# Quantising by two ScalarE passes and transposing by the DMA crossbar in the feed-forward stage

## What was changed

Quantising moves from VectorE to ScalarE, in two passes: one multiplies by the scale and adds 1536 into float16, the other takes 1536 off into bfloat16. SyncE then issues a transposing DMA for each quarter, from `q2b` to `q2T`. The eight TensorE transposes and their evictions go. TensorE now issues all four quarters of f1 before f2. ScalarE's GELUs and squares of the next tile stand between the quantising passes, the junk output of the square moves to the slots of `hp`, and `sums` waits for the square in place of the GELU. Stores of the output go out behind the transposes of the next tile.

```diff
     q2 = [at(f"q2{i}", [128, HID], F16, rT + 8192 * i) for i in range(2)]
+    q2b = [at(f"q2b{i}", [128, HID], BF16, rT + 8192 * i) for i in range(2)]
-    sqt = at("sqt", [128, E], BF16, rT + 28672)
+    sqj = [at(f"sqj{i}", [128, E], BF16, rK + 8192 + 4096 * i) for i in range(2)]
...
+            for t in range(NTIL):
+                for i in range(4):
+                    e.wait_ge(sem["qs_act"], 4 * t + i + 1)
+                    if t > 0:
+                        e.wait_ge(sem["f2_pe"], 4 * (t - 1) + i + 1)
+                    e.dma_start_transpose(bass.AP(q2T, i * 1024, [[HID, 128], [128, 8], [1, 128]]),
+                                          q2b[t % 2][:, i * 1024:(i + 1) * 1024]).then_inc(sem[f"d_q{i}"], 16)
+                if t > 0:
+                    store(t - 1)
+            store(NTIL - 1)
...
             def f2(t, k):
-                e.wait_ge(sem["te_act"], N_T2[t] + k + 1)
+                if k % 2 == 0:
+                    e.wait_ge(sem[f"d_q{k // 2}"], 16 * (t + 1))
...
             for t in range(NTIL):
                 if t + 1 < NTIL:
-                    for i in range(3):
+                    for i in range(4):
                         f1(t + 1, i)
-                t2(t, 0)
-                t2(t, 1)
-                if t + 1 < NTIL:
-                    f1(t + 1, 3)
                 for k in range(8):
                     f2(t, k)
-                    if k < 6:
-                        t2(t, k + 2)
-                    elif k == 6 and t + 2 < NTIL:
+                    if k == 6 and t + 2 < NTIL:
                         t1(t + 2, 0)
                         t1(t + 2, 1)
...
-            def t2(t, k):
-                untransposed(q2T[:, k * 512:(k + 1) * 512])
+            def rounded(t, i):
+                e.wait_ge(sem["sc_dve"], t + 1)
+                e.activation(q2[t % 2][:, i * 1024:(i + 1) * 1024], gt[t % 2][:, i * 1024:(i + 1) * 1024], AF.Identity,
+                             bias=MAGIC, scale=col(QI + t % 2)).then_inc(sem["qm_act"], 1)
+            def shifted(t, i):
+                e.wait_ge(sem["qm_act"], 4 * t + i + 1)
+                e.activation(q2b[t % 2][:, i * 1024:(i + 1) * 1024], q2[t % 2][:, i * 1024:(i + 1) * 1024], AF.Identity,
+                             bias=-MAGIC, scale=1.0).then_inc(sem["qs_act"], 1)
...
-                t2(t, 0)
-                t2(t, 1)
+                rounded(t, 0)
+                rounded(t, 1)
+                shifted(t, 0)
+                shifted(t, 1)
+                if more and t > 0:
+                    gelu(t + 1, 0)
+                rounded(t, 2)
+                if more and t > 0:
+                    square(t + 1, 0)
+                rounded(t, 3)
+                if more and t > 0:
+                    gelu(t + 1, 1)
+                shifted(t, 2)
+                if more and t > 0:
+                    square(t + 1, 1)
+                shifted(t, 3)
                 if more:
                     gelu(t + 1, 2)
                     square(t + 1, 2)
                     gelu(t + 1, 3)
-                t2(t, 2)
-                if more:
                     square(t + 1, 3)
-                for k in range(3, 8):
-                    t2(t, k)
...
                 if n >= 2:
-                    e.wait_ge(sem["g_act"], n - 1)
+                    e.wait_ge(sem["sq_act"], n - 1)
...
-                mine(e.reciprocal(col(G1 + 10), col(G1 + 9)))
+                e.reciprocal(col(QI + b), col(G1 + 9)).then_inc(sem["sc_dve"], 1)
                 yield
-
-            def quantise(t):
-                b = t % 2
-                ready()
-                for i in range(4):
-                    e.tensor_scalar(q2[b][:, i * 1024:(i + 1) * 1024], gt[b][:, i * 1024:(i + 1) * 1024], col(G1 + 10),
-                                    MAGIC, ALU.mult, ALU.add).then_inc(sem["q2_dve"], 1)
```

More of the change, by code:

```diff
@@ L149 @@
         BG[free[i * len(free) // NW]] = base + i
-N_T1 = [0, 2] + [4 + 10 * t + 8 for t in range(NTIL - 2)]
-N_T2 = [4 + 10 * t if t < NTIL - 1 else 4 + 10 * (NTIL - 2) + 8 for t in range(NTIL)]
 class Bump:
@@ L268, in build_program @@
     BST, A1M, A1S, VE, RS, A1D, MV = 18, 30, 31, 32, 40, 48, 50
-    GS, GQ, G1, G2, NEG = 64, 72, 80, 92, 94
+    GS, GQ, G1, G2, NEG, QI = 64, 72, 80, 92, 94, 96
     def x1_ap(t, c0=0, c1=E):
@@ L284, in build_program @@
         "d_c d_wk0 d_wk1 d_wv d_wo d_x0 d_x1 d_x2 d_x3 d_x4 d_x5 d_x6 d_x7 d_st0 d_st1 d_st2 d_st3 d_sp0 d_sp1 d_sp2 d_sp3 "
-        "d_w1 d_w2 d_ob d_xr0 d_xr1 d_xr2 d_b1 d_b2 d_l1 d_l2 d_out0 d_out1 d_out2 "
+        "d_w1 d_w2 d_ob d_xr0 d_xr1 d_xr2 d_b1 d_b2 d_l1 d_l2 d_out0 d_out1 d_out2 d_q0 d_q1 d_q2 d_q3 "
         "one_pool s_pe e_act z_pool z_dve av_pe nm_dve fl_pe fe_dve bg_dve dself xb_pool ve_dve rs_pool x1_dve "
-        "q1_dve t_pe te_act f1_pe b1_dve g_act sq_act q2_dve f2_pe fo_dve ob_pool x2_pool pself").split()
+        "q1_dve t_pe te_act f1_pe b1_dve g_act sq_act sc_dve qm_act qs_act f2_pe fo_dve ob_pool x2_pool pself").split()
     with contextlib.ExitStack() as stk:
@@ L343, in _, with store @@
             e.dma_start(b2r[:, :], bass.AP(b2_d, 0, [[0, 128], [1, E]])).then_inc(sem["d_b2"], 16)
-            for t in range(NTIL):
+            def store(t):
                 e.wait_ge(sem["ob_pool"], t + 1)
                 e.dma_start(out_d[t * 128:(t + 1) * 128, :], xr[t % 3][:, :]).then_inc(sem[f"d_out{t % 3}"], 16)
+            for t in range(NTIL):
[8 more added lines that the diff above has]
+            store(NTIL - 1)
             for k in range(3):
@@ L602, in t1 @@
                 i.then_inc(sem["t_pe"], 1)
-            def t2(t, k):
[L605 to L610, removed]
             def f1(t, i):
                 if i == 0:
-                    e.wait_ge(sem["te_act"], N_T1[t] + 2)
+                    e.wait_ge(sem["te_act"], 2 * t + 2)
                     if t == 0:
@@ L645, in f2 @@
                                      start=(cc == 0), stop=(cc == HC - 1))
-                if k == 7:
+                if k % 2 == 1:
                     r.then_inc(sem["f2_pe"], 1)
@@ L717, in square @@
                 e.wait_ge(sem["g_act"], 4 * t + i + 1)
-                e.activation(sqt[:, :], seg, AF.Square, bias=0.0, scale=1.0,
+                e.activation(sqj[i % 2][:, :], seg, AF.Square, bias=0.0, scale=1.0,
                              accum_out=col(GQ + gc)).then_inc(sem["sq_act"], 1)
@@ L729, in _ @@
                 more = t + 1 < NTIL
-                if more:
+                if more and t == 0:
                     for i in range(2):
-                        gelu(t + 1, i)
-                        square(t + 1, i)
-                t2(t, 0)
-                t2(t, 1)
+                        gelu(1, i)
+                        square(1, i)
+                rounded(t, 0)
[14 more added lines that the diff above has]
+                shifted(t, 3)
                 if more:
@@ L888, in front @@
                 else:
-                    e.wait_ge(sem["t_pe"], N_T1[t - 1] + 2)
+                    e.wait_ge(sem["t_pe"], 2 * t)
                 e.wait_ge(sem["rs_pool"], k + 1)
@@ L954, in second @@
                 e.tensor_scalar(col(G2 + b), col(G1 + 9), col(WSC + 1), None, ALU.mult)
-                mine(e.reciprocal(col(G1 + 10), col(G1 + 9)))
+                e.reciprocal(col(QI + b), col(G1 + 9)).then_inc(sem["sc_dve"], 1)
                 yield
-            def quantise(t):
-                b = t % 2
-                ready()
-                for i in range(4):
-                    e.tensor_scalar(q2[b][:, i * 1024:(i + 1) * 1024], gt[b][:, i * 1024:(i + 1) * 1024], col(G1 + 10),
-                                    MAGIC, ALU.mult, ALU.add).then_inc(sem["q2_dve"], 1)
-                    if i % 2 == 1:
-                        yield
             def output(t):
@@ L971, in output @@
                     e.wait_ge(sem[f"d_out{t % 3}"], 16 * (t // 3))
-                e.wait_ge(sem["f2_pe"], t + 1)
+                e.wait_ge(sem["f2_pe"], 4 * t + 4)
                 e.scalar_tensor_tensor(xr[t % 3][:, :], psA[:, :], col(G2 + t % 2), x1b[:, :], ALU.mult,
@@ L999, in side @@
                 if t > 0:
-                    yield from quantise(t)
                     yield from final(t - 1, kept)
@@ L1017, in _ @@
                             for _ in second(0):
-                                pass
-                            for _ in quantise(0):
                                 pass
```

## What the kernel has to compute

```python
def act_quant_fake(x):
    scale = 127.0 / jnp.clip(jnp.max(jnp.abs(x), axis=-1, keepdims=True), EPS, None)
    return jnp.clip(jnp.round(x * scale), -128.0, 127.0) / scale

def bitlinear(x, w, b):
    dqx = act_quant_fake(x)       # in value
    dqw = weight_quant_fake(w)    # -1, 0 or 1, times one scale
    return jnp.einsum('btd,hd->bth', dqx, dqw) + b

h = layernorm(x, ln1_w, ln1_b)
h = bitlinear(h, w1, b1)               # 1024 -> 4096
h = jax.nn.gelu(h, approximate=False)
h = layernorm(h, ln2_w, ln2_b)
out = bitlinear(h, w2, b2)             # 4096 -> 1024

x = layernorm(x + attention(x))
x = layernorm(x + ffn(x))
```

## Baseline

| | |
|---|---|
| Time, median of 3 runs | 1439.97 us (1437.65 to 1440.58) |
| Time of the profiled execution | 1439.56 us |
| Its span on the slowest core | 1437.4 us |
| PE busy | 1257.4 us (87%) |
| DVE busy | 869.7 us (61%) |
| ACT busy | 781.9 us (54%) |
| DMA queue q1 (hardware), share of 16 engines | 25.2% |
| L643, second product: PE busy, idle before it | 249.1 us, 26.4 us, ended by ACT q2T L696 |
| L608, transposes of its input, 840 to 1380 us: PE busy, idle before it | 42.0 us, 15.8 us, ended by DVE q L962 |

### Profiler output for the unedited kernel

The page is one execution under the profiler, slowest core; times in us unless marked ns, Lnnn a source line. Parts: engine busy times, 40 slices in busy tenths (PEclk is TensorE's granted clock), DMA queues, the critical chain, the costliest instruction groups (busy, mean ns, idle before and its releaser), DMA issues.

```text
span 1437.1 us, 30998 instructions; the slowest of 8 cores (1432.0 to 1437.4 us)
## 1 busy us (share of the span) xinstructions
PE 1257.4 (87%) x10500; PEld 637.8 (44%) x10500; DVE 869.7 (61%) x1237; ACT 781.9 (54%) x1058; POOL 171.8 (12%) x271
## 2 busy tenths in 40 slices
PE   3899999999999999999558847498999999999896
PEld 1444555555455555545324413244444444444442
DVE  1322257667565565747224526678888888888874
ACT  0245668778687787979535612244444444444441
POOL 3000000000000000000023321011111111121111
PEclk9999999999999999999679978799999999999998
DMA  9921147777455554626852271000000000000000
GB/s 137 151 67 14 33 104 201 202 210 228 104 136 122 140 149 108 188 75 170 208 168 73 60 158 33 1 15 16 15 16 16 16 16 16 15 28 18 16 15 30
DMA packets 45936, 125.30 MB, mean 87 GB/s; under 512 B 4704, under 2 KB 21088, under 8 KB 44128
## 3 DMA queue, kind: packets, MB, share of 16 engines
q1 hardware_dynamic: 34272, 101.84, 25.2%
q0 software_dynamic: 11376, 19.40, 9.4%
q10 hardware_dynamic: 144, 2.10, 0.5%
HBM read 125.94 MB, written 16.78 MB: 99 GB/s over the span
## 4 chain that ended last, share of the span: by engine, by line
PE 65%; DVE 14%; issue 8%; DMA 7%; POOL 3%; ACT 2%; DVEq 0%; POOLq 0%; ACTq 0%; SPq 0%
PE pf L488 14%; PE psA L643 12%; PE psS L540 11%; PE pf L498 9%; PE psA L566 8%; PE psS L626 7%; DMA xr<-xq 3%; DVE hp L917 3%; DMA wo_s<-wo 3%; PE pf L523 2%; DVE q L962 2%; DMA wv_s<-wv 1%; POOL st L404 1%; PE pf L608 1%; ACT ptb L684 1%
## 5 line engine op out<-in xcount | busy, mean ns | idle before, releaser
L684 ACT ACTIVATE ptb<-psS 128x1024 bf16<-128x1024 f32 (+7 forms) x640 | 546.9, 876 | 241.0 <-PE psS L540 129.1
L566 PEld LDWEIGHTS psA<-vv,ptb 128*128 128x128 bf16 x4352 | 214.7, 98 | 153.4 <-issue 41.5
L643 PE MATMUL psA<-w2s,q2T 128*128 128x512 fp8e4 x1024 | 249.1, 388 | 26.4 <-ACT q2T L696 26.4
L488 PE MATMUL pf<-xT,wkq_s 128*128 128x512 bf16 x768 | 237.5, 389 | 26.0 <-DMA xT<-xt 18.7
L566 PE MATMUL psA<-vv,ptb 128*128 128x65 bf16 x4352 | 240.4, 194 | 16.8 <-DVE ptb L860 8.8
L540 PE MATMUL psS<-qT,kT 64*128 64x512 bf16 (+7 forms) x1280 | 228.6, 353 | 15.5 <-ACT ptb L684 11.7
L626 PE MATMUL psS<-w1s,q1T 128*128 128x512 fp8e4 x1024 | 231.9, 386 | 2.8 <-ACT q1T L696 2.8
L711 ACT ACTIVATE gt<-hp 128x1024 bf16<-128x1024 f32 x64 | 67.7, 1058 | 168.6 <-DVE hp L917 168.6
L626 PEld LDWEIGHTS psS<-w1s,q1T 128*128 128x128 bf16 x1024 | 100.9, 99 | 124.4 <-issue 10.9
L643 PEld LDWEIGHTS psA<-w2s,q2T 128*128 128x128 bf16 x1024 | 96.7, 99 | 127.7 <-issue 36.5
L498 PE MATMUL pf<-wv_s,xT 128*128 128x512 bf16 x512 | 137.1, 385 | 7.0 <-DVE vv L803 3.7
(11 more groups left out here) (86 smaller groups left out, 1028.0 us busy)
## 6 DMA issues: line engine op xcount, KB each, us to landing
stage<-w1t SPq DMA_DIRECT2D x64, 512.0 KB, 5.5
stage<-w2t SPq DMA_DIRECT2D x64, 512.0 KB, 5.5
xT<-xt POOLq DMA_DIRECT2D x8, 1024.0 KB, 43.0
wspill<-tern SPq DMA_DIRECT2D x64, 128.0 KB, 2.7
xr<-xq SPq DMA_DIRECT2D x16, 512.0 KB, 3.9
out<-xr SPq DMA_DIRECT2D x16, 512.0 KB, 2.6
wkq_s<-wkq POOLq DMA_DIRECT2D x8, 512.0 KB, 8.9
w1s<-wspill SPq DMA_DIRECT2D x4, 1024.0 KB, 15.6
```

The source lines that it names most:

```text
L488: i = e.matmul(bank[:, :], wkq[:, o:o + 128], x, start=(ec == 0), stop=(ec == EC - 1))
L566: i = e.matmul(psA[:, h * 512 + c * 65:h * 512 + (c + 1) * 65], ptb[:, po:po + 128], vv[:, vo + 65 * h:vo + 65 * (h + 1)], start=(kb == 0 ...
L643: r = e.matmul(psA[:, nn * 512:(nn + 1) * 512], q2T[:, cc * 128:(cc + 1) * 128], w2s[:, cc * E + nn * 512:cc * E + (nn + 1) * 512], start= ...
L684: e.activation(bass.AP(ptb, (g % 3) * 1024 + noff(g), [[3 * 1024, 128], [512, 2], [1, w]]), bass.AP(psS[g % 2], noff(g), [[1024, 128], [51 ...
```

## Measured

Run time went down by 1.2%.

The changed kernel takes 1422.15 us (median of 4 runs, 1421.08 to 1423.23); the kernel before, on the same chip, takes 1440.28 us. The ratio is 0.9884, with a 95% interval of 0.9872 to 0.9896: 18 us, or 1.2%, faster.

What follows compares the result with a forecast made beforehand. VectorE was taken to bound the kernel before; in the changed loop, 17.7 us of ScalarE work plus 13.75 us of second normalisation make 31.45 us, gaining 0.8 us a tile, 12 us over 15 tiles: 1428 us, range 1414 to 1466.

Steps and rivals of the forecast that it cites:

- VectorE bounds the period, not TensorE: Feed-forward stage before the change: period 32.25 us, 13.75 us of it second normalisation on VectorE; TensorE waits 26.4 us in all.
- The new loop: Changed feed-forward period: 17.7 us of ScalarE work from the reciprocal, then 13.75 us of second normalisation, 31.45 us.
- eight quantising passes: ScalarE after the reciprocal: eight passes of 1024 columns, about 1.0 us each, 8.0 us in all.
- the GELUs and squares: ScalarE in the new loop: four GELUs and four squares at 1.05 plus 0.19 us, 9.9 us, less some overlap.
- If VectorE alone bounded, the period would fall to 29.6 us: Feed-forward stage: four VectorE passes of 0.65 us leave, 2.6 us a tile, or 40 us over 15 periods.
- The period before: Feed-forward stage before the change: 32.25 us from one reciprocal ending the activation statistics to the next.
- The drain of the last tile stays about equal: End of the last tile: no real change claimed, as the first quarter reaches the crossbar after three passes.
- the three passes: Last tile's drain: ScalarE passes ahead of the first quarter's arrival at the crossbar; no separate cost given.
- The crossbar: Four 256 KB transposes a tile on one queue: slack while each lands within about 8 us; estimate 1 us each.
- The rival of 9 us each: Crossbar transposes of many small pieces: four need 36 us a tile, time about 1495 us; chance of slower overall 0.31.

## Review

### Why the prediction came out as it did

The main cause: the four rounding passes left VectorE. They stood ahead of the sums (the scaling of the first product into `hp`) that the next tile's last GELUs and squares wait for, and these stand ahead of 13.8 us of second normalisation, which closes the loop. A period is the time from the reciprocal that ends one tile's scale to the next tile's. From the reciprocal to the end of the fourth sums VectorE needed 15.62 us before and needs 14.11 us now. The mean of the 13 middle periods fell from 32.50 to 30.82 us, 21.8 us in all; the first period and the drain gave 3.5 us back. With the rounding alone moved to ScalarE and TensorE's transposes kept, the kernel took 1423.57 us (ratio 0.9888), as with the whole change (1422.15 us, ratio 0.9884). With the crossbar alone, the rounding left on VectorE, it took 1435.37 us (ratio 0.9974).

Point by point:

- Direction and size: 1428 us was forecast and 1422.15 us came, inside the range of 1414 to 1466. The forecast gain was 12 us and the measured one 18 us, so terms of the sum were off. The gain of a period was more than twice the forecast one, 1.68 in place of 0.8 us. That the total came within 6 us is in part luck: the forecast spread its gain over 15 periods and put the ends at nothing, and in the result it lies in 13 periods, with 3.5 us lost at the ends.
- "VectorE bounds the period, not TensorE", said of the kernel before: right. There the last GELU waits 2.18 us for VectorE's fourth sums. TensorE does not bound the changed kernel either. Eight groups of transposes, given back to TensorE as idle work, took its wait for sums from 30.1 to 9.2 us over 12 periods and left the time at 1423.41 us.
- The new loop, ScalarE's passes in series and then the second normalisation: the path was right, and its size was off. It was summed as 17.7 us plus 13.75 us, 31.45 us; measured are 16.97 us (1142.31 to 1159.28) plus 13.76 us, 30.73 us, in the commonest period. In the trace ScalarE has no gap on that stretch. Its eight quantising passes take 7.95 us from start to start (8.0 forecast). The mis-sized term is the GELUs and squares, 1.24 us each with their accumulator read, 9.9 us in all: they take 8.9 us. Four of the eight stand ahead of a quantising pass, and from their start to its start are 1.04 us (1146.39 to 1147.43).
- "If VectorE alone bounded, the period would fall to 29.6 us", the old period less the four passes: too low. The fourth sums came only 1.51 us earlier, since about 1.1 us of the first normalisation moved ahead of them. VectorE's own path in the changed kernel is nearly as long as ScalarE's. Its third sums end 11.9 us after the reciprocal, and two GELUs and two squares follow, 4.9 us. With four ScalarE passes a tile taken out, the common period fell by only 0.25 us, to about 30.5 us, though TensorE has only 28.0 us of work in one of 30.73. Four idle VectorE passes put ahead of the second sums added 1.9 us a period; the same four behind the fourth sums added none. So the two engines are within 0.3 us of each other, and neither is the bound alone.
- The period before was read from one tile, 32.25 us. The 13 middle ones have a mean of 32.50 us and go up to 33.18. With the period after, this makes 1.68 us a period in place of 0.8.
- "The drain of the last tile stays about equal": wrong. It grew from 28.7 to 31.3 us. The second product of the last tile starts 6.8 us after the reciprocal in place of 3.4, since three ScalarE passes and the landing of a transpose stand ahead of it, where one VectorE pass, TensorE's first transposes and their evictions stood. The forecast named the three passes and gave them no cost against these. A kernel that keeps TensorE's transposes, with four ScalarE passes ahead of the first eviction, had a drain of 31.5 us too. The forecast left out the first period as well, 0.9 us longer.
- The crossbar: right that it has slack in the middle periods. The transposes landed in 3.0 to 4.3 us, median 3.1, and 12 middle periods show no wait for them; where the slack ends, put at about 8 us, no run tests. The rival of 9 us each did not happen. The pieces are small: packets under 512 bytes rose from 4704 to 72288, 1056 for each of the 64 transposes. The DMA share of the stretch from 960 to 1340 us rose from 0.04 to 0.24; a fifth of 30.8 us over four transposes is 1.5 us for 256 KB, an estimate of about 170 GB/s. In 3.2 us with transposes under way (1146.8 to 1150.0) the engines were 84% busy and moved 164 GB/s. The Trainium skill, "DMA: Bandwidth & Descriptors", Latency and other measured facts, has 261 GB/s with a non-contiguous middle dimension and 350 to 400 GB/s else; both figures of this case are lower, but neither is a long stream at full load.
- What the crossbar gives by itself, with the rounding left on VectorE, is 0.26%, small but clear of noise. In the kernel before, an eviction of 0.6 us stood between the last GELU and the last square of the loop, and the crossbar takes it out. In that kernel and in the one with only the crossbar the fourth sums end 15.62 us after the reciprocal; from there to the second normalisation are 2.88 us with the eviction and 2.60 us without it. With the rounding on ScalarE the crossbar adds nothing clear of noise (1423.57 and 1422.15 us).

The Trainium skill, "Advanced Engine Details and Errata", X-Bar Transpose (TRN2), calls transposing DMAs as fast as regular ones. In this trace a 256 KB transpose within SBUF lands in 3.1 us and a plain 512 KB store of the output in 2.9 us, so per byte the landing takes about twice as long, and for pieces of this size the measurement goes against the page.

### What to carry to other kernels

When work moves between engines, look for what each piece stands ahead of, not at the sum of busy time: four passes of VectorE cost 1.9 us a period in one place and nothing in another. Where a long block such as this second normalisation waits for its inputs (2.86 us here), follow every engine that feeds it back to the start of the period. Two engines here had no gap, and their paths differed by 0.3 us; shortening the longer one alone gave about 0.3 us a period. Take the period as the mean over all tiles, and price the first and last tile apart, since there nothing hides a longer path to the operand.

### What was unexpected

- ScalarE had no gap between the reciprocal and the second normalisation, and still taking 4 us of its work out of each tile moved the ends and hardly the middle: the first period went from 26.73 to 22.96 us and the last from 30.74 to 27.82 us, while the common period moved from 30.73 to about 30.5.
- With 2.65 us of VectorE work gone, the fourth sums came only 1.51 us earlier, because about 1.1 us of other side work moved ahead of them. Whether keeping it behind them would gain more, no run tests; the ScalarE path, 0.3 us longer already, speaks against it.
- A ScalarE pass that writes float16 from bfloat16 took 1.14 us in the mean and one that takes 1536 off 1.04 us, against 0.65 us for the same rounding on VectorE. The slower engine was the better place, since on it the passes fit beside a VectorE path of nearly the same length.
- With the four idle VectorE passes early, TensorE waited up to 3.8 us at a time for sums, and its mean granted clock over 960 to 1340 us was 0.96, where the changed kernel had 1.00 with waits of at most 1.8 us. TensorE was not the bound in either: VectorE waited 0.3 us in all ahead of its sums over 960 to 1360 us.
